# Slot tables, row order and one early product in a four-layer audio tower

## What was changed

With one expert a token, the weights of the slots (all one, and never read) are no longer made: the one-hot product for them, half of the table's columns, the weights' reduction and the final copy go. With two experts a token, ScalarE makes this part of each chunk in eight small multiplies, and TensorE waits for both engines. The first routed layer numbers its rows by partition (row p * 32 + t), so that the store, the ids in the tables and the later loads follow that order, with 32 KB and 4 KB runs in DRAM. In the MLP's third pass the first half product is issued ahead of the scales' transpose and matmul.

```diff
@@ layer_norm: reading the rows back
-   rows[u * UNIT:(u + 1) * UNIT, :].rearrange("(t p) c -> p t c", p=TT)).then_inc(arrived[u], 16)
+   rows[0:TOK, :].rearrange("(p t) c -> p t c", t=NT)[:, u * UT:(u + 1) * UT, :]).then_inc(arrived[u], 16)
@@ routed_layer: storing them
-   store = StoreRows([(x_rows.rearrange("(t p) c -> p t c", p=TT), keep[:])], rows_stored)
+   in_order = x_rows.rearrange("(t p) c -> p t c", p=TT) if adding else x_rows.rearrange("(p t) c -> p t c", t=NT)
+   store = StoreRows([(in_order, keep[:])], rows_stored)
@@ assign_slots
+   KINDS = 2 if adding else 1
-   filled = L.sb("filled", [TT, 2, CHUNK, 2, TILES])
+   filled = L.sb("filled", [TT, 2, CHUNK, KINDS, TILES])
-   table_ps = L.ps("table_ps", [P, 2, TILES])
+   table_ps = L.ps("table_ps", [P, KINDS, TILES])
@@ gpsimd
-   nc.gpsimd.iota(ids_i[:], [[TT, NT]], base=1, channel_multiplier=1)
+   nc.gpsimd.iota(ids_i[:], [[TT if adding else 1, NT]], base=1, channel_multiplier=1 if adding else NT)
@@ tensor, in each chunk
    pe.wait_ge(hot_ready, c + 1)
+   if adding:
+       pe.nop(nofuse=True)
+       pe.wait_ge(part_ready, c + 1)
@@ scalar
+   if adding:
+       for c in range(J // CHUNK):
+           act.wait_ge(in_tile_ready, c + 1)
+           if c >= 2:
+               act.nop(nofuse=True)
+               act.wait_ge(hot_used, c - 1)
+           for j in range(CHUNK):
+               at = c * CHUNK + j
+               ins = nc.scalar.activation(filled[:, c % 2, j, 1, :], in_tile[:, c % 2, j, :], ACT.Copy, scale=part[:, at:at + 1])
+           ins.then_inc(part_ready, 1)
@@ vector, before the chunks
-   V.tensor_tensor(chosen[:], hot[:], position[:], ALU.mult)
-   st.then(V.tensor_tensor(total[:], hot[:], sel[:], ALU.mult))
-   V.reduce_sum(slot[:, mine], chosen[:], AX.X)
-   st.then(V.reduce_sum(part[:, mine], total[:], AX.X))
+   if adding:
+       V.tensor_tensor(total[:], hot[:], sel[:], ALU.mult)
+   st.then(V.tensor_tensor(chosen[:], hot[:], position[:], ALU.mult))
+   if adding:
+       V.reduce_sum(part[:, mine], total[:], AX.X)
+   st.then(V.reduce_sum(slot[:, mine], chosen[:], AX.X))
@@ vector, in each chunk
    st.then(V.tensor_tensor(in_tile[:, c % 2, :, :], ..., each(tile, TILES), ALU.is_equal))
+   if adding:
+       dve.sem_inc(in_tile_ready, 1)
    V.tensor_tensor(filled[:, c % 2, :, 0, :], in_tile[:, c % 2, :, :], each(flat_ids, TILES), ALU.mult)
-   V.tensor_tensor(filled[:, c % 2, :, 1, :], in_tile[:, c % 2, :, :], each(part, TILES), ALU.mult)
@@ vector, at the end
-   V.tensor_copy(weight[:], table_ps[:, 1, :])
+   if adding:
+       V.tensor_copy(weight[:], table_ps[:, 1, :])
@@ quantised_mlp, third pass, tensor
+   product(u_ps[0], upT, xT, 0, 0).then_inc(u_ready, 1)
    sau.on_pe(pe, turned_ps, spread_ps)
-   for s in range(2):
-       product(u_ps[s], upT, xT, 0, s).then_inc(u_ready, 1)
+   product(u_ps[1], upT, xT, 0, 1).then_inc(u_ready, 1)
```

More of the change, by code:

```diff
@@ L1273, in assign_slots @@
         total_ps = L.ps("total_ps", [TT, NT * E])
-        table_ps = L.ps("table_ps", [P, 2, TILES])
-        const, chosen_ready, counted, hot_ready, hot_used, steps = (L.sem(n) for n in (
-            "const", "chosen_ready", "counted", "hot_ready", "hot_used", "steps"))
+        table_ps = L.ps("table_ps", [P, KINDS, TILES])
+        const, chosen_ready, counted, in_tile_ready, part_ready, hot_ready, hot_used, steps = (L.sem(n) for n in (
+            "const", "chosen_ready", "counted", "in_tile_ready", "part_ready", "hot_ready", "hot_used", "steps"))
         with nc.Block() as block:
@@ L1304, in _ @@
                     ins.then_inc(hot_used, 1)
+            @block.scalar
+            def _(act):
+                if adding:
[8 more added lines that the diff above has]
+                        ins.then_inc(part_ready, 1)
             @block.vector
@@ L1350, in _ @@
                         dve.wait_ge(hot_used, c - 1)
+                    if adding:
+                        dve.nop(nofuse=True)
                     st.then(V.tensor_tensor(in_tile[:, c % 2, :, :], number[:].unsqueeze(1).broadcast_to([TT, CHUNK, TILES]), each(tile, TILES),
                                             ALU.is_equal))
+                    if adding:
+                        dve.sem_inc(in_tile_ready, 1)
                     V.tensor_tensor(filled[:, c % 2, :, 0, :], in_tile[:, c % 2, :, :], each(flat_ids, TILES), ALU.mult)
-                    V.tensor_tensor(filled[:, c % 2, :, 1, :], in_tile[:, c % 2, :, :], each(part, TILES), ALU.mult)
                     V.tensor_tensor(in_lane[:, c % 2, :, :], lanes[:].unsqueeze(1).broadcast_to([TT, CHUNK, P]), each(lane, P),
```

## The computation

```python
h = h + L0_ffn(layernorm(h))     # 8 experts, one a token
h = h + L1_attn(layernorm(h))    # recurrent mix
h = h + L1_ffn(layernorm(h))     # quantised MLP
...
h = h + L3_ffn(layernorm(h))     # 8 experts, two a token

def L0_ffn(x):                   # the chosen expert's output is not scaled
    idx = argmax(softmax(x @ Wg + bg))
    return (gelu(x @ W1[idx] + b1[idx]) @ W2[idx] + b2[idx])

def L1_ffn(x):                   # act_qdq rounds to steps of max|.| / 32767
    x = act_qdq(x)
    up, gate = act_qdq(x @ dq(w_up).T), act_qdq(x @ dq(w_gate).T)
    gate = act_qdq(gate * fixed_qdq_u16(sigmoid(gate)))
    return act_qdq(gate * up) @ dq(w_down).T

def L3_ffn(x):
    values, idx = top_k(x @ router, 2)
    return sum(softmax(values)[e] * expert[idx[e]](x) for e in (0, 1))
```

## Where the time went without the edit

| what | us |
|---|---|
| median of three runs | 3417.71 |
| the profiled execution, its own time | 3428.81 |
| its span in the trace | 3427.0 |
| TensorE busy (share of the span) | 2968.7 (87%) |
| VectorE busy | 1775.0 (52%) |
| ScalarE busy | 1349.5 (39%) |
| GpSimd busy | 944.4 (28%) |
| first routed layer: store of the rows issued | 351.60 |
| layer norm behind it: its eight adds of the loaded rows start | 517.33, 521.57, 525.82, 530.04, 534.30, 538.52, 542.78, 547.57 |
| third pass of the MLP: first VectorE instruction / first product | 1391.60 / 1393.74 |
| two-expert layer: tables from the first chunk's first instruction to the last sum's end | 2854.68 to 2883.79 |

### Its profile

The page is one execution under the profiler, slowest core; times in us unless marked ns, Lnnn a source line. Parts: engine busy times, 40 slices in busy tenths (PEclk is TensorE's granted clock), DMA queues, the critical chain, the costliest instruction groups (busy, mean ns, idle before and its releaser), DMA issues. The chain is left out here.

```text
span 3427.0 us, 59994 instructions
## 1 busy us (share of the span) xinstructions
PE 2968.7 (87%) x20300; PEld 2125.0 (62%) x20301; DVE 1775.0 (52%) x3150; ACT 1349.5 (39%) x2240; POOL 944.4 (28%) x1053
## 2 busy tenths in 40 slices
PE   8798674999999598887898879899999885999997
PEld 6565553677776443366565545566666334999996
DVE  5444335788888639754455547144455755111111
ACT  3454243445454439532334334333333111333442
POOL 0102364666666100002222213100000751333332
PEclk9898795999999799997999989999999897999998
DMA  2001452000000000000000000000000313666665
GB/s 99 16 0 37 135 161 69 2 2 2 2 2 2 28 0 0 0 0 16 1 0 0 0 4 9 6 9 9 9 11 4 123 44 127 183 184 181 177 181 154
DMA packets 68315, 170.59 MB, mean 50 GB/s; under 512 B 11167, under 2 KB 42865, under 8 KB 57750
## 3 DMA queue, kind: packets, MB, share of 16 engines
q1 hardware_dynamic: 50901, 139.96, 12.2%
q0 software_dynamic: 17280, 28.85, 4.5%
HBM read 138.81 MB, written 34.06 MB: 50 GB/s over the span
## 5 line engine op out<-in xcount | busy, mean ns | idle before, releaser
L914 DVE SCALAR_TENSOR_TENSOR h<-f2ex_y_ps,f_sel,h 125x256 f32 x512 | 212.2, 477 | 281.8 <-PE f2ex_y_ps L872 281.2
L1467 PEld LDWEIGHTS f3ex_hid_ps<-f3ex_xT,f3ex_w_now 128*128 128x128 f32 x2240 | 263.2, 194 | 5.3 <-issue 1.8
L1467 PE MATMUL f3ex_hid_ps<-f3ex_xT,f3ex_w_now 128*128 128x128 f32 x2240 | 263.8, 277 | 1.2 <-DVE f3ex_xT L1508 0.7
L1479 PE MATMUL f3ex_y_ps<-f3w_w,f3ex_hidT 128*128 x1120 | 253.2, 380 | 0.0
L860 PE MATMUL f2ex_hid_ps<-f_xT,f2ex_w 128*128 x512 | 226.8, 586 | 9.2 <-DMA f2ex_w<-in_f_w_dram 9.2
L872 PE MATMUL f2ex_y_ps<-f2ex_w,f2ex_hid 128*125 128x256 f32 x1024 | 231.5, 380 | 0.0
L872 PEld LDWEIGHTS f2ex_y_ps<-f2ex_w,f2ex_hid 128*125 128x125 f32 x1024 | 192.0, 188 | 54.8 <-ACT f2ex_hid L897 29.4
L1479 PEld LDWEIGHTS f3ex_y_ps<-f3w_w,f3ex_hidT 128*128 128x128 f32 x1120 | 207.9, 191 | 24.9
L1551 ACT ACTIVATE f3ex_hidT<-f3ex_hid_ps,f_b 128x128 f32<-128x128 f32 x560 | 155.8, 375 | 153.9 <-PE f3ex_hid_ps L1467 153.5
L3477 DVE COPY_PREDICATED m_a<-m_inside,m_a_ps 128x1024 f32<-128x1024 int32 x128 | 193.9, 1578 | 39.6 <-PE m_a_ps L3253 39.6
L1445 POOL DMA_INDIRECT f_y_rows<-f3ex_y,f_target x70 | 111.0, 1585 | 313.0 <-DVE f3ex_y L1526 310.0
(11 more groups left out here) (622 smaller groups left out, 6490.0 us busy)
## 6 DMA issues: line engine op xcount, KB each, us to landing
f3ex_w_now<-in_f_w_dram SPq DMA_DIRECT2D x70, 1024.0 KB
f0ex_w_now<-in_f_w_dram SPq DMA_DIRECT2D x40, 256.0 KB, 3.0
f3w_w<-in_f_w_dram SPq DMA_DIRECT2D x1, 8192.0 KB, 40.3
f2ex_w<-in_f_w_dram SPq DMA_DIRECT2D x32, 128.0 KB, 2.1
f_x_rows<-f0p_keep SPq DMA_DIRECT2D x1, 4000.0 KB
m1ln_got<-f_y_rows SPq DMA_DIRECT2D x8, 500.0 KB
f_y_rows<-h SPq DMA_DIRECT2D x1, 4000.0 KB
f_x_rows<-f3p_keep SPq DMA_DIRECT2D x1, 4000.0 KB
```

The costliest lines, as they stand in the source:

```text
L914: ins = nc.vector.scalar_tensor_tensor(out=mine, in0=y, scalar=weight, in1=mine, op0=ALU.mult, op1=ALU.add)
L1467: ins = nc.tensor.matmul(hid_ps[at % 2][m // PER][:, m % PER, :], w1_now[:, at % W1_DEEP, k * F + m * P:k * F + (m + 1) * P], xT[:, at % 2 ...
L1479: ins = nc.tensor.matmul(y_ps[s][:], hidT[:, s, m, :], w2_sb[:, ds(e, 1), m * C:(m + 1) * C].rearrange("p a f -> p (a f)"), start=(m == 0) ...
```

## Expected

All four touched places were taken to lie between stages that wait for each other, so gains reach the end. Terms of 3, 3, 1 and 4 us sum to 11 us: 3407 us, range 3401 to 3415.

## Measured

The kernel needs nearly the same time, 0.39% less.

| | before | changed |
|---|---|---|
| median of 20 runs each, us | 3424.2 (3415.71 to 3429.82) | 3409.43 (3404.69 to 3414.75) |
| ratio, with its 95% interval | | 0.9961 (0.9955 to 0.9968) |
| profiled execution, its own time / span | 3428.81 / 3427.0 | 3412.27 / 3410.5 |

By the ratio the changed kernel is faster by 0.39%, which is 0.0039 * 3424.2 = 13.4 us; the two medians lie 14.8 us apart. Lines of the changed kernel's file lie up to 24 further down.

The account below looks back on a forecast made before the run.

Parts of the forecast that it names:

- The first gather waits for the store, not for the tables: 3 us.: First expert layer's start: it waits for the normalised rows' store, which 32 KB runs shorten by 6 to 13%: 3 us.
- The layer norm's eight loads, 0.27 to 0.5 us a unit: 3 us in all.: Layer norm behind the first expert layer: 4 KB runs speed its eight row loads, 3 us in all, at most 6.
- The early product fills idle time and loses some again behind it: 1 us.: MLP's third pass: a product ahead fills TensorE's idle time, but the scale's 1.5 us become idle behind it: 1 us gained.
- VectorE loses a 0.73 us instruction from each of eight chunks, and ScalarE keeps up: 4 us.: Two-expert layer's tables: pace-setting VectorE drops 0.73 us a chunk, ScalarE's some 2 us fit the new pace: 4 us.
- Gathers of rows 32 KB apart may land later.: First expert layer: 40 gathers and 40 stores each half a microsecond later, 20 us lost, 3427 us; slower by over 0.2%: 0.06.

## Looking back

### Why the prediction was right, and which of its terms were not

The main cause of the 13.4 us is shortened waits that do lie on the path, 8.1 us by the traces: 3.4 us for the store of the rows, 3.5 us for the two-expert tables, and 1.2 us on average in the layer norm behind the first expert layer. A second cause, almost as large and not foreseen, is TensorE's granted clock: 6.1 us in the softmax attention, which the change doesn't touch, and 1.5 us in two passes of the MLP, which the early product touches but which were as short without it. These terms add up to 15.7 us where the ratio gives 13.4 and the medians 14.8, so they hold to about 2 us.

The forecast time of 3407 us near the measured 3409.43 is in part luck. It was counted from 3417.71 us, a median of three runs of the kernel before; over 20 runs that kernel takes 3424.2, and the forecast gain of 11 us from there gives 3413, still inside the range.

- **"The first gather waits for the store, not for the tables: 3 us."** Right. With runs of 32 KB the stretch from routing's first instruction to the first gather is 33.9 to 34.2 us in all six traces that have the new order, and 37.3 to 37.5 us in all five that don't. Shorter tables alone were worth nothing: with them and the old order it took 37.5 us. Behind the faster store they were worth 0.2 us (33.9 us with them, 34.2 with the row order alone). The reading behind the forecast was that a store from 125 partitions uses five of the 16 DMA engines: the share was 0.34 before and 0.31 after, and the rate rose from 121 to 131 GB/s, 8%. The Trainium skill, "DMA: Bandwidth & Descriptors", in "Why a DMA increments its semaphore by 16 and not by 1", says that a DMA runs on the largest number of engines up to 16 that divides the outermost dimension of both sides. By that rule 125 gives 5, in either order, and the trace agrees with its share of 0.34 before (5.4 of 16) and 0.31 after (5.0).
- **"The layer norm's eight loads, 0.27 to 0.5 us a unit: 3 us in all."** Mis-sized. From the first issue to the next stage's first instruction the traces have 50.3 us on average in five kernels with the old order and 49.1 in six with the new one, so the term is 1.2 us. Between the first add and the seventh the adds did come closer, 3.94 to 4.05 us apart instead of 4.25, which is 0.2 to 0.3 us a unit. The forecast counted 0.27 to 0.5 for all eight units. But the last add came 4.8 to 5.1 us behind the seventh in either order, and the first load landed no earlier, 6.5 to 7.8 us after its issue with the new order and 6.5 to 7.4 with the old. In the profiled pair nothing was left (37.0 us from the first issue to the last add, 36.9 before), as the changed kernel's trace has the latest first load of all, 7.8 us.
- **"The early product fills idle time and loses some again behind it: 1 us."** The size came out, the cause is not shown. The two passes took 202.4 us instead of 203.9 in the pair. But with the scales ahead again they took 202.0 us, and the kernel 3406.38 us, no slower. What the short ones have in common is the clock: over the same 20 us around the start of the third pass it was 0.74 in the changed kernel, 0.74 with the scales ahead again, and 0.66 in the kernel before. The early product alone made the kernel before 8.2 us faster, with 201.9 us for the passes and a clock of 0.74, so it may move the clock; at an equal clock the passes with the early product (201.6 to 202.4 us in six traces) and without it (202.0) hardly differ.
- **"VectorE loses a 0.73 us instruction from each of eight chunks, and ScalarE keeps up: 4 us."** Right: 3.5 us in the traces, and with VectorE making the weights again the kernel took 3412.81 us, 3.4 us more. The pace gained 0.54 us a chunk (2.68 us instead of 3.22), less than the instruction taken away. ScalarE's 2.06 us a chunk ended last, by 0.1 to 0.2 us, and did not set a slower pace.
- **"Gathers of rows 32 KB apart may land later."** Did not come: a gather landed 3.6 us after its issue in the median, as before, TensorE's matmuls sat idle 11.5 us for gathered rows (12.6 before), and the stage from the first gather to the first load behind it took 120.9 to 123.1 us with the new order, 121.2 to 122.7 with the old.
- **What no step had.** The sum of 11 us was near 13.4 partly because an unforeseen gain replaced the missing one. The softmax attention took 464.4 us instead of 470.5. Its instructions are the same, but its first 60 us ran at granted clocks of 0.78 and 0.89 instead of 0.63 and 0.77 of 2.4 GHz. With a memset of 0.72 us ahead of it the old clocks and 470.5 us were back. The Trainium skill, "TensorE: Matmul & The Clock Gate", in "What's actually happening", says that the throttled state is the default and that activity lifts it. The trace agrees in part: the clock fell to 0.50 behind idle stretches of TensorE, as around the first routed layer's tables from 354 us on, but it also stayed at 0.50 from 370 to 382 us, where TensorE ran the table products without a pause. The same section says that the same kernel meets the gate at a different phase from run to run. The two traces of the unchanged kernel agree in the recurrent mix (102.0 and 77.7 us of low clock), and not in the attention (57.5 and 57.4 us). It also advises not to fit a model to such starts, since they are under 1% of a kernel: 6.1 us are 0.18% of this one, and yet nearly half of what four changes won.

Open stays how the change moves the attention to its better start. The row order alone did not (470.9 us), the early product alone half did (467.5), and the changed kernel kept the short one without the early product (464.4) and lost it without the row order (471.3). Two longer pauses did not bring it back. One thing orders all eleven traces: how long after the clock's last fall the attention's layer norm starts its first normalisation. It is 2.8 to 3.0 us where the attention took 464.2 to 464.4 us (the changed kernel, and the two that lack only the early product or ScalarE's weights), 3.2 us where it took 467.5 (the early product alone), and 3.4 us or more where it took 470.4 to 471.3, the 0.7 us pause with 3.8 and the long pauses with 6.9 and 7.0 among them. The clock's fall in the kernel before and in the changed one, where that normalisation starts at 1584.6 and at 1581.1:

```profile
1580.00:1581.00 1.00, 0.00 (x0) 0.00 (x0) 0.00 (x0) 0.00 (x0) 0.00 (x0) 0.93 0.00 0
1581.00:1582.00 1.00, 0.00 (x0) 0.00 (x0) 0.00 (x0) 0.00 (x0) 0.00 (x0) 0.50 0.00 0
```

```profile
1577.00:1578.00 1.00, 0.00 (x0) 0.00 (x0) 0.00 (x0) 0.00 (x0) 0.00 (x0) 1.00 0.00 0
1578.00:1579.00 1.00, 0.00 (x0) 0.00 (x0) 0.00 (x0) 0.00 (x0) 0.00 (x0) 0.54 0.00 0
```

That a stage's length goes with less than a microsecond ahead of it is what these traces show; the rule behind it is not shown.

### What to carry to other kernels

Look for the transfer that a stage really waits for before shortening its arithmetic: here earlier tables by themselves were worth nothing, and longer runs in DRAM for the same store 3.4 us. When an engine sets the pace of a loop of chunks, an operation can be moved to an idle one: here a 0.73 us instruction was worth 0.54 us a chunk, as the other engine's 2.06 us stayed under the new pace of 2.68. For gains under half a per cent, take each part away and put each in alone, and compare stage by stage: totals contain several microseconds of clock that can't be put down to one part.

### What the runs showed of the hardware that was not expected

- Half the columns did not make the table products faster. At the low clock 64 matmuls of 80 columns with their weight loads took 13.94 us (first start to last end), and 64 of 40 columns 13.88 us, 0.22 us each either way; the single durations were 422 and 414 ns. The granted clock stayed at 0.50 through these 14 us of work.
- Loads that are queued much faster are delivered only a little faster. With 4 KB runs the eight issues took 16.4 to 18.1 us instead of 26.4 to 27.2, and the first seven adds that wait for the loads came 3.94 to 4.05 us apart instead of 4.25.
- Two profiled executions of the same kernel, 3427.0 and 3417.4 us long, differ by 7.2 us in the recurrent mix alone, which is twice what the largest of the shortened waits gives.
